# Strip attentions: unused products ahead of each fill of the first batch's prologue and among the first scores

## The chip, the core and the metric

The kernel runs on one core of a Trainium2 chip. The metric is the time of one execution on the device in microseconds (us). The core's engines run side by side, each in its own order: TensorE (PE) does matrix products and transposes and writes them to PSUM banks, VectorE (DVE), ScalarE (ACT) and GpSimd (POOL) do the rest, and semaphores join them. PE's clock is granted at one of two levels, 1.2 GHz (shown as 0.50) and 2.4 GHz (shown as 1.00).

## The reference

`x` is (4, 512, 256) in float32. Eight sublayers follow each other, each as `x = x + f(layernorm(x))`: a wide attention (16 heads of 128), a feed-forward with ternary weights, a differential attention, the same feed-forward again, a splat attention, a mixture of experts, a rotary attention, and the same mixture again. The three attentions that the change touches have 16 heads of width 16 and a causal softmax. Cut to the core:

```
differential: softmax(q1 k1') v - lam * softmax(q2 k2') v, RMS-normed; q = x Wq + bq, 16 heads, two maps
splat:        (1-blend) softmax(q k'/4) v + blend softmax(q k'/4 + splat features of q and k) v
rotary:       softmax(rope(q) rope(k)'/4) v
each:         out = attn @ Wo
```

## The kernel before

The program is a row of stages: `big`, `differential`, `splat`, `moe`, `rope`, `moe`. The stages `differential`, `splat` and `rope` are built by one function, `build_strips`. In differential and splat it also does the feed-forward that stands before the attention.

**Slots.** Every engine walks through the same numbered slots (`first_slot` to `last_slot`), and what it does in a slot is written out ahead of time. Slot 0 is the first scores of the first batch. Slots below 0 are the first batch's prologue.

**Lanes.** A lane is a share of one head's causal 512x512 scores, in blocks of 128 (`QUERY_LANES`): kinds 0 and 1 have 512 columns in one product, or 384 and 128 in two, kind 2 has 256. Four heads' strips lie on the four quarters of the partitions, and neighbouring lanes are of neighbouring heads, so a lane uses 32 of PE's 128 rows, or 16 in splat's first map. Twelve lanes are a unit (one map of four heads): four of kind 0, four of kind 1, four of kind 2. Here the first two kinds are called long, the third short. In slot n, `scores(n)` (L1771 in the profile) makes lane n's scores in one of three banks; VectorE takes their maxima (L2117), and lane n + 3 waits for these. `E_LAG` slots later (30 in differential and splat, 18 in rope) `shifted_scores` (L1789, L1794, L1800) makes the scores again, transposed and with the maximum taken off, in the banks `E_BANKS`; ScalarE takes their exponentials, and later slots sum the values.

**Fills.** All else that PE does goes through two further banks in turn, in an order `plan` of fills, each with its slot: `fT`/`xT` transpose the normed rows (L1677), `fy` is the feed-forward (L1692, L1695), `q`, `k`, `v` (and `qf`, `kf` in splat) are projections (L1671), the strips are transposes again, `top strip` too. A fill waits until the fill two before it has been drained by VectorE or ScalarE, and some wait for more. Every float32 product shows in the trace as two records of PE, a transpose as one. With negative slots there are 13 fills in differential (2 fT, 2 fy, 2 xT, 2 q, k, v, 3 strips), 22 in splat (2 fT, 2 fy, 2 xT, 10 projections, 2 strips, and the second batch's 2 fT and 2 fy), and 10 in rope (2 xT, 6 projections, 2 strips). Between slot 0 and the first shifted scores there are six transposing fills in differential; in splat two transposing fills in slots 12 and 13, a projection in slot 16, and in slots 17 to 29 six projections and three transposing fills; in rope five transposing fills (four before slot 14) and projections in slots 14 and 16.

PE's loop per slot is: scores, shifted scores, values, then the slot's fills. Before the first loop of differential and splat, `make_ffn_weights` stands (L1654, L1658).

Of the kernel before, what the change touches and what calls it, by code (L numbers as in the profile page):

```python
# [15 lines left out]
P = 128  # L16
# [1368 lines left out]
S_BANKS, E_BANKS, M_BANKS = (0, 1, 2), (3, 4, 5), (6, 7)  # L1385
# [9 lines left out]
def build_strips(c, kind, ins):  # L1395

    nc = c.nc
# [12 lines left out]
    E_LAG = span + 6  # L1410
# [5 lines left out]
    def batch_slot(b):  # L1416
        return b * per_batch * LANES
# [12 lines left out]
    for b in range(B):  # L1430
        start = batch_slot(b)
# [34 lines left out]
    def due(slot):  # L1466
        return [f[1:] for f in plan if f[0] == slot]
# [47 lines left out]
    def after(eng, counter, n):  # L1515
        eng.wait_ge(counter.sem, counter.at(0, n))

    with ExitStack() as ctx:
# [92 lines left out]
        def m_bank(n):  # L1611
            return c.bank[:, M_BANKS[n % 2], :]

        def wait_drained(eng, *fill):
            n = number[fill]
            after(eng, m_drained[owner(fill[0])], drains_up_to(n))
# [17 lines left out]
        def _(pe):  # L1634
            def make_feature_weights():

                for n in ("wq_out", "wk_out", "blocks"):
                    after(pe, loaded[n], 16)
                for side in range(2):
                    for k in range(KD):  # L1640
                        for half in range(KD):
                            at = k * D + half * P
                            last = nc.tensor.matmul(c.bank[:, side, at:at + P],
                                                    w_out["wq_out" if side == 0 else "wk_out"][:, half, k * P:(k + 1) * P],
                                                    held["blocks"][:, half, :], start=True, stop=True)
                after(pe, per_splat_ready, 1)
                last = nc.tensor.matmul(c.bank[:, 2, 0:3 * P], c.all_ones[:, :], on_diagonal[:, :, :].rearrange("p a b -> p (a b)"),
                                        start=True, stop=True)
                last.then_inc(feature_w_filled.sem, 1)
# [107 lines left out]
            def scores(lane):  # L1757

                u, lane_kind, j = unit_of(lane)
                b, g, m = group_of(u)  # L1760
                if lane % span == 0:
                    wait_drained(pe, "k strip" if kind != "differential" else "k2 strip", b, g)
                if lane >= len(S_BANKS):
                    after(pe, max_ready, lane - len(S_BANKS) + 1)
                rows = strip_rows(j, m)
                s = b * NG + g
                bank = c.bank[:, S_BANKS[lane % len(S_BANKS)], :]
                queries = strip["q"][:, s % strip["q"].shape[1], :]
                keys = strip["k2" if m and kind == "differential" else "k"][:, s % 3, :]
                for i, at in QUERY_LANES[lane_kind]:  # L1770
                    last = nc.tensor.matmul(bank[:, at:at + (i + 1) * P], queries[rows, i * P:(i + 1) * P],  # L1771
                                            keys[rows, 0:(i + 1) * P], start=True, stop=True)
                last.then_inc(s_filled.sem, 1)

            def shifted_scores(lane):

                u, lane_kind, j = unit_of(lane)
                b, g, m = group_of(u)
                if lane % span == 0:
                    wait_drained(pe, f"{topped} top strip", b, g)  # L1780
                if lane >= len(E_BANKS):
                    after(pe, exp_done, lane - len(E_BANKS) + 1)
                rows = slice(STRIP * j, STRIP * (j + 1))
                s = b * NG + g
                bank = c.bank[:, E_BANKS[lane % len(E_BANKS)], :]
                for i, at in KEY_LANES[lane_kind]:
                    for part in range(NT):
                        first = at + part * STRIP
                        nc.tensor.matmul(bank[:, first:first + STRIP], future[rows, part, :], eye[rows, :],  # L1789
                                         start=(at == 0 and part == 0), stop=False, skip_group_check=True)  # L1790
                queries = top_strip[:, s % 2, :]
                if kind == "splat":
                    for i, at in KEY_LANES[lane_kind]:
                        nc.tensor.matmul(bank[:, at:at + T - i * P], minus[rows, m, :], queries[rows, i * P:T],  # L1794
                                         start=False, stop=False, skip_group_check=True)
                    queries = strip["q"][:, s % 3, :]
                keys = strip["k2" if m and kind == "differential" else "k"][:, s % 3, :]
                rows = strip_rows(j, m)
                for i, at in KEY_LANES[lane_kind]:
                    last = nc.tensor.matmul(bank[:, at:at + T - i * P], keys[rows, i * P:(i + 1) * P],  # L1800
                                            queries[rows, i * P:T], start=False, stop=True, skip_group_check=True)
                last.then_inc(e_filled.sem, 1)

            def values(bank, b, part, tiles):

                u = b * per_batch + part
                g = part // maps
                for i in tiles:
                    for j in range(HG):
                        last = nc.tensor.matmul(bank[STRIP * j:STRIP * (j + 1), i * P:T],  # L1810
                                                v_rows[:, b % 2, i, (g * HG + j) // kv_repeat, :],
                                                pT[:, u % 2, j, KEY_AT[i]:KEY_AT[i] + T - i * P],
                                                start=(i == 0), stop=(i == NT - 1))
                return last
# [5 lines left out]
            for slot in range(first_slot, last_slot + 1):  # L1820
                if kind == "splat" and slot == batch_slot(0) + MOMENTS:
                    make_feature_weights()
                if slot == E_LAG:
                    if kind == "splat":
                        after(pe, minus_made, 2)
                    if make_masks:
                        after(pe, eye_ready, 1)
                        after(pe, future_loaded, future_loaded.per)
                if 0 <= slot < lanes:
                    scores(slot)  # L1830
                if 0 <= slot - E_LAG < lanes:
                    shifted_scores(slot - E_LAG)
                u, at = divmod(slot - V_LAG, LANES)
                if at == 0 and 0 <= u < units:
                    n = number[("values", *divmod(u, per_batch))]
                    assert plan[n - 2][0] < slot
                    wait_drained(pe, *plan[n - 2][1:])
                    after(pe, exp_done, LANES * (u + 1))
                    values(m_bank(n), *divmod(u, per_batch), range(1))
                for f in due(slot):  # L1840
                    fill(*f)

        @block.scalar
# [1145 lines left out]
```

## Time and profile before

| what | value |
|---|---|
| median of 3 runs | 3735.81 us (3734.43 to 3746.81) |
| profiled execution, its own time | 3743.37 us |
| its span, first to last instruction | 3741.7 us |
| mean granted clock of PE | 0.935 |
| PE busy, share of the span | 95% |
| VectorE, ScalarE, GpSimd busy | 47%, 29%, 7% |
| first scores to first shifted scores: differential, splat, rope | 918.0 to 954.0, 1568.9 to 1611.2, 2826.3 to 2853.1 us |

The median is over whole runs; the trace comes from one further execution. Times inside the trace count from the span's start. A busy PE is not PE at its peak: a record counts the same at half clock and at full, and with 16 rows or 128.

### The profile page before, as it was taken

To read this page: it belongs to the slowest core of one execution; us is meant where nothing else is said; L and a number is where in the kernel's file an instruction comes from. 1 tells how busy PE (TensorE), PEld (TensorE's weight loads), DVE (VectorE), ACT (ScalarE), POOL (GpSimd) and SP (SyncE) were. 2 spreads that over 40 slices of the span, in tenths; PEclk is the share of its full clock that TensorE was granted. 3 is DMA by queue.
4 is the path that set the end of the run, shared out by engine and by line. 5 is a ranking of instruction groups with operands and counts; after the bars stand their busy time and mean duration, and the time that the engine had idled before them with its cause. 6 is when DMAs were issued, how large, how long until landed. Compare 5 with 4: busy or idle time off the path is not lost. (4 is left out here: it accounts for less than half of the span.)

```text
span 3741.7 us, 59202 instructions
## 1 busy us (share of the span) xinstructions
PE 3553.9 (95%) x23550; PEld 2146.0 (57%) x23550; DVE 1748.4 (47%) x5751; ACT 1090.5 (29%) x2235; POOL 258.4 (7%) x311
## 2 busy tenths in 40 slices
PE   8999999997999998799999988999989998899998
PEld 5666666664656565466566654444446665444444
DVE  4454544444556462555454523333336554333333
ACT  2333333331345353144444431000003443100000
POOL 0000000001021121011010010000000000000000
PEclk9999999997899997789897879999998998999999
DMA  2111111110000000000000010122210001112221
GB/s 70 44 43 46 45 44 44 46 44 18 1 2 2 2 2 1 23 1 2 1 2 1 2 55 11 32 45 32 33 21 1 2 2 55 11 32 45 32 33 31
DMA packets 32865, 89.64 MB, mean 24 GB/s; under 512 B 6005, under 2 KB 9717, under 8 KB 30329
## 3 DMA queue, kind: packets, MB, share of 16 engines
q1 hardware_dynamic: 29160, 76.38, 8.8%
q0 software_dynamic: 3472, 9.97, 0.9%
q8 instruction: 169, 2.77, 0.3%
q14 instruction: 64, 0.52, 0.0%
HBM read 67.33 MB, written 2.10 MB: 19 GB/s over the span
## 5 line engine op out<-in xcount | busy, mean ns | idle before, releaser
L2117 DVE CUSTOM_DVE_ANT_0 splat_added<-bank,strip_mask 128x384 f32<-128x384 f32 (+3 forms) x512 | 231.3, 488 | 237.9 <-PE bank L1771 236.4
L2117 DVE CUSTOM_DVE_ANT_0 differential_added<-bank,strip_mask 128x384 f32<-128x384 f32 (+3 forms) x512 | 231.9, 487 | 154.6 <-PE bank L1771 148.3
L1771 PE MATMUL bank<-splat_k_strip,splat_q_strip 32*128 32x128 f32 (+7 forms) x1024 | 296.4, 522 | 6.6 <-DVE splat_tops L2117 6.6
L1800 PE MATMUL bank<-splat_q_strip,splat_k_strip 16*128 16x512 f32 (+7 forms) x1024 | 293.4, 492 | 0.0
L1771 PE MATMUL bank<-differential_k_strip,differential_q_strip 32*128 32x512 f32 (+3 forms) x1024 | 268.0, 492 | 11.5 <-DVE differential_q_rows L2117 10.7
L1800 PE MATMUL bank<-differential_top_strip,differential_k_strip 32*128 32x512 f32 (+3 forms) x1024 | 272.8, 481 | 0.0
L587 DVE COPY big_pT<-bank 128x128 f32<-128x128 f32 (+3 forms) x256 | 125.5, 490 | 311.3 <-PE bank L420 310.2
L1876 ACT ACTIVATE splat_pT<-bank 128x512 f32<-128x512 f32 (+1 forms) x384 | 189.6, 524 | 250.1 <-PE bank L1800 247.9
L1789 PE MATMUL bank<-strip_eye,strip_future 32*128 32x32 bf16 x5120 | 255.6, 175 | 0.8 <-ACT differential_pT L1876 0.2
L2641 ACT ACTIVATE moe_silu<-bank 128x512 f32<-128x512 f32 x64 | 38.2, 597 | 739.0 <-PE bank L2536 739.0
L397 PE MATMUL bank<-x_normed_T,big_w 128*128 128x512 f32 x512 | 246.1, 604 | 0.7 <-ACT x_normed_T L241 0.7
L1876 ACT ACTIVATE differential_pT<-bank 128x512 f32<-128x512 f32 (+1 forms) x384 | 185.3, 524 | 209.0 <-PE bank L1800 208.2
L526 ACT ACTIVATE big_probs<-bank,big_neg_max 128x128 f32<-128x128 f32 (+3 forms) x256 | 134.4, 527 | 364.8 <-DVE big_neg_max L574 364.8
L2529 PE MATMUL bank<-moe_xeT,moe_w 128*128 128x512 f32 x512 | 236.8, 605 | 0.0
L1771 PEld LDWEIGHTS bank<-splat_k_strip,splat_q_strip 32*128 32x128 f32 (+1 forms) x1024 | 155.6, 210 | 86.1 <-issue 49.8
L1789 PEld LDWEIGHTS bank<-strip_eye,strip_future 32*128 32x128 bf16 x5120 | 179.4, 92 | 20.1 <-issue 5.9
L2794 DVE SCALAR_TENSOR_TENSOR x_resid<-bank,moe_share,x_resid 128x256 f32<-128x256 f32 x256 | 106.2, 477 | 180.2 <-PE bank L2574 180.2
L1771 PEld LDWEIGHTS bank<-differential_k_strip,differential_q_strip 32*128 32x128 f32 x1024 | 140.3, 196 | 75.4 <-DVE differential_q_rows L2117 36.0
L409 PE MATMUL bank<-big_kT,big_qT 128*128 128x128 f32 (+3 forms) x512 | 177.5, 442 | 0.0
L1800 PEld LDWEIGHTS bank<-splat_q_strip,splat_k_strip 32*128 32x128 f32 (+1 forms) x1024 | 164.8, 205 | 21.0 <-issue 2.5
L2529 PEld LDWEIGHTS bank<-moe_xeT,moe_w 128*128 128x128 f32 x512 | 92.0, 189 | 139.6 <-issue 139.6
L428 PE MATMUL bank<-big_pT,big_v 128*128 128x512 f32 (+3 forms) x512 | 154.9, 447 | 12.8 <-DVE big_pT L587 12.5
(379 smaller groups left out, 6499.9 us busy)
## 6 DMA issues: line engine op xcount, KB each, us to landing
big_w<-in_big_w SPq DMA_DIRECT2D x64, 449.0 KB, 3.2
moe_w<-in_moe_w SPq DMA_DIRECT2D x16, 1248.0 KB, 5.4
moe_rep<-moe_softT SPq DMA_DIRECT2D x128, 128.0 KB
big_wo<-in_big_wo POOLq DMA_DIRECT2D x64, 128.0 KB, 2.3
moe_sw<-in_moe_shared SPq DMA_DIRECT2D x2, 1088.0 KB, 5.2
out<-x_resid SPq DMA_DIRECT2D x1, 2048.0 KB, 7.5
x_resid<-in_x POOLq DMA_DIRECT2D x1, 1536.0 KB, 8.2
x_resid<-in_x SPq DMA_DIRECT2D x1, 512.0 KB, 3.9
```

Source lines behind the costliest of these rows:

```text
L397: last = nc.tensor.matmul(c.bank[:, (QV, K)[part], :], cols(k), c.xnT[:, k, :], start=(k == 0), stop=(k == KD - 1))
L409: nc.tensor.matmul(c.bank[:, bank, 0:width], qT[:, slot, i * P:width], kT[:, slot, 0:width], start=True, stop=False)
L428: mm = nc.tensor.matmul(c.bank[:, OTB, j * P:T], v[:, slot, j, :], pT[:, slot, j, j * P:T], start=(j == 0), stop=(j == NT - 1))
L526: nc.scalar.activation(probs[:, i, 0:width], c.bank[:, S0 + i % 2, 0:width], ACT.Exp, bias=neg_max[:, slot, i:i + 1], accum_out=total[:, s ...
L587: nc.vector.tensor_copy(pT[:, slot, 0:i + 1, i * P:(i + 1) * P], c.bank[:, TB, 0:(i + 1) * P].rearrange("p (j q) -> p j q", q=P))\
L1771: last = nc.tensor.matmul(bank[:, at:at + (i + 1) * P], queries[rows, i * P:(i + 1) * P], keys[rows, 0:(i + 1) * P], start=True, stop=True)
L1789: nc.tensor.matmul(bank[:, first:first + STRIP], future[rows, part, :], eye[rows, :], start=(at == 0 and part == 0), stop=False, skip_grou ...
L1800: last = nc.tensor.matmul(bank[:, at:at + T - i * P], keys[rows, i * P:(i + 1) * P], queries[rows, i * P:T], start=False, stop=True, skip_ ...
L1876: nc.scalar.activation(pT[:, u % 2, j, LANE_AT[lane_kind]:LANE_AT[lane_kind] + width], c.bank[:, E_BANKS[lane % len(E_BANKS)], 0:width], A ...
L2117: last = nc.vector.tensor_tensor_reduce(scratch, bank[:, at:at + width], mask[:, T - width:T], 1.0, -3e38, ALU.add, ALU.max, top)
L2529: nc.tensor.matmul(c.bank[:, bank, :], cols(e, "w1", start=k * W1 + (i + 1) * P, n=P), xeT[:, u % 2, k, :], start=(k == 0), stop=False)
L2794: last = nc.vector.scalar_tensor_tensor(xs, c.bank[:, Y + t // 2, t % 2 * D:(t % 2 + 1) * D], share[:, b * NT + t, e:e + 1], xs, ALU.mult, ...
```

## The change

A helper issues products of the identity with a block of ones, full height, into the last of the `E_BANKS`. Nothing reads the result: the first shifted scores that use this bank come later and start it afresh. In the slots from 0 until before `E_LAG`, two such products come behind the scores; in the slots below 0, three come ahead of each fill, before the fill's own wait.

```diff
@@ -1801,6 +1801,11 @@
                                             queries[rows, i * P:T], start=False, stop=True, skip_group_check=True)
                 last.then_inc(e_filled.sem, 1)
 
+            def keep_busy(n):
+
+                for _ in range(n):
+                    nc.tensor.matmul(c.bank[:, E_BANKS[-1], 0:P], c.ident[:, :], c.all_ones[:, :], start=True, stop=True)
+
             def values(bank, b, part, tiles):
 
                 u = b * per_batch + part
@@ -1837,7 +1842,11 @@
                     wait_drained(pe, *plan[n - 2][1:])
                     after(pe, exp_done, LANES * (u + 1))
                     values(m_bank(n), *divmod(u, per_batch), range(1))
+                if 0 <= slot < E_LAG:
+                    keep_busy(2)
                 for f in due(slot):
+                    if slot < 0:
+                        keep_busy(3)
                     fill(*f)
```

## Rows read from the trace of the kernel before

**Rows 1.** The page: span, engine shares, and slices of PE's clock in tenths.
```profile
span 3741.7 us, 59202 instructions
...
PE 3553.9 (95%) x23550; PEld 2146.0 (57%) x23550; DVE 1748.4 (47%) x5751; ACT 1090.5 (29%) x2235; POOL 258.4 (7%) x311
...
PEclk9999999997899997789897879999998998999999
```

**Rows 2.** Table by stretch: length, busy us (records) of each engine, clock, DMA.
```profile
920.90:954.00 33.10, 31.75 (x95) 17.43 (x95) 19.20 (x86) 3.51 (x6) 1.01 (x1) 0.50 0.00 0
954.00:961.80 7.80, 7.80 (x36) 4.38 (x33) 1.59 (x9) 0.60 (x1) 0.00 (x0) 0.50 0.01 2
...
1590.60:1611.10 20.50, 20.50 (x93) 13.53 (x92) 11.02 (x43) 6.22 (x9) 0.00 (x0) 1.00 0.00 1
...
883.60:897.50 13.90, 13.14 (x29) 7.60 (x28) 2.59 (x12) 1.28 (x3) 0.00 (x0) 0.52 0.02 4
...
1551.00:1566.00 15.00, 9.78 (x27) 6.19 (x28) 4.93 (x18) 2.34 (x4) 1.01 (x1) 0.50 0.00 1
2805.50:2811.90 6.40, 5.64 (x17) 4.56 (x18) 0.00 (x0) 1.17 (x2) 0.00 (x0) 0.50 0.00 0
...
1572.80:1589.90 17.10, 16.13 (x45) 9.02 (x44) 10.61 (x50) 1.17 (x2) 1.01 (x1) 0.50 0.00 0
```

**Rows 3.** Timeline of PE, differential's first scores: start, us, operation, records, idle before.
```profile
917.98 1.13 PE L1771 MATMUL bank<-differential_k_strip,differential_q_strip 32*128 32x512 f32 x6 [0.73 <-ACT differential_k_strip L1863]
920.01 11.88 PE L1771 MATMUL bank<-differential_k_strip,differential_q_strip 32*128 32x512 f32 x34 [0.90 <-DVE differential_q_rows L2117]
...
946.16 1.11 PE L1677 MATMUL bank<-ident,x_normed 128*128 128x128 f32 x4
947.20 2.07 PE L1771 MATMUL bank<-differential_k_strip,differential_q_strip 32*128 32x512 f32 x2
949.20 1.11 PE L1677 MATMUL bank<-ident,x_normed 128*128 128x128 f32 x4
...
954.04 0.23 PE L1789 MATMUL bank<-strip_eye,strip_future 32*128 32x32 bf16 x2
```

**Rows 4.** Timeline of PE, splat's first scores.
```profile
1568.88 1.13 PE L1771 MATMUL bank<-splat_k_strip,splat_q_strip 16*128 16x512 f32 x6
...
1590.58 1.13 PE L1771 MATMUL bank<-splat_k_strip,splat_q_strip 32*128 32x384 f32 x4
...
1593.29 1.99 PE L1671 MATMUL bank<-splat_wq,x_normed_T 128*128 128x256 f32 x8
1595.21 1.13 PE L1771 MATMUL bank<-splat_k_strip,splat_q_strip 32*128 32x384 f32 x4
1596.27 0.66 PE L1677 MATMUL bank<-ident,splat_k_rows 128*128 128x128 f32 x4
1596.86 0.69 PE L1771 MATMUL bank<-splat_k_strip,splat_q_strip 32*128 32x256 f32 x2
1597.48 1.99 PE L1671 MATMUL bank<-splat_wk,x_normed_T 128*128 128x256 f32 x8
...
1611.18 0.26 PE L1789 MATMUL bank<-strip_eye,strip_future 32*128 32x32 bf16 x4
```

**Rows 5.** Timeline of PE, rope's first scores.
```profile
2826.30 1.13 PE L1771 MATMUL bank<-rope_k_strip,rope_q_strip 32*128 32x512 f32 x6 [0.68 <-ACT rope_k_strip L1863]
...
2839.60 1.22 PE L1771 MATMUL bank<-rope_k_strip,rope_q_strip 32*128 32x256 f32 x2
2840.74 1.12 PE L1677 MATMUL bank<-ident,x_normed 128*128 128x128 f32 x4
...
2853.13 0.26 PE L1789 MATMUL bank<-strip_eye,strip_future 32*128 32x32 bf16 x4
```

**Rows 6.** Timeline of PE, differential's prologue.
```profile
913.42 1.95 PE L1671 MATMUL bank<-differential_wv,x_normed_T 128*128 128x128 f32 x16
915.21 0.60 PE L1677 MATMUL bank<-ident,differential_q_rows 128*128 128x128 f32 x4
```

## The prediction

> **What bounds the kernel now.** I read the page first [rows 1]: TensorE (PE) is busy for 95% of the span, and its granted clock stands at full (2.4 GHz) in most slices and lower in some. With a busy share that high, hardly any wait ahead of PE is left to gain, so what can still be gained lies in the stretches at the lower level, half (1.2 GHz). Then I read a table by stretch [rows 2]. The stretch behind the first scores of differential shows what matters here: from 920.9 to 954 PE is busy 31.75 of 33.1 us and the clock is 0.50. The same happens in splat from 1572.8 to 1589.9. PE is the bound there; it has work and runs it at half speed. Last I read PE's timeline through the first scores of the three stages [rows 3 to 5], for two things: what a piece of work costs when it stands alone, and which pieces run beside each other.
>
> The second is what the argument turns on. A lane of scores uses 32 or 16 of the array's 128 rows. From 920.01, 34 records (13 lanes) take 11.88 us at half clock, 0.91 us a lane [rows 3], although one lane alone takes 2.00 us at half clock (947.20 to 949.20). So neighbouring lanes, which stand on different rows, run beside each other. Where a full-height fill stands between two lanes, it starts only when the lane ahead is through, and the next lane waits for it: 946.16, 947.20, 949.20 follow each other without overlap.
>
> **What the change adds.** Nothing is removed and no wait is added. Each product is full height (128 rows, 128 columns, float32), two records. It stands in PE's order and writes a bank that nothing reads before a later score starts it afresh. The count from the code: ahead of the fills with a negative slot, 13 in differential, 22 in splat (four are the second batch's) and 10 in rope, three products each, 135 in all; behind each of the first scores, two in each of 30, 30 and 18 slots, 156 in all. Other engines get nothing new.
>
> *Prices at full clock.* Sixteen records of a 128x128 float32 product take 913.42 to 915.21, 0.112 us each [rows 6]. Two products are four records, 0.45 us back to back. Four transposes of the same shape between two lanes take 1596.27 to 1596.86, 0.59 us [rows 4]; the surplus of 0.14 us is the change from a lane to full height and back. I take 0.60 us for a slot's two products. Beside this row stands a rule of the Trainium skill, TensorEngine Tiling (Array Packing), section Key Properties: to change the tiling mode drains TensorE. It speaks against the change, and the trace agrees with its 0.14 us; without that surplus the sum below would be 78 x 0.15 = 12 us smaller. A lane alone costs 1.06 us (512 columns, or 384 and 128: 1595.21 to 1596.27), or 0.62 us (256 columns: 1596.86 to 1597.48). A projection's fill costs 1.92 us (1593.29 to 1595.21), a transposing fill 0.59 us. So a long slot is 1.66 us, a short one 1.22.
>
> *Prices at half clock.* A lane costs 2.00 us, the four transposes 946.16 to 947.20, 1.04 us, which I take for two products as well [rows 3]; a lane of 256 columns 2839.60 to 2840.74, 1.14 us [rows 5]; a projection's fill I take at twice 1.92, 3.8 us. A long slot is 3.04 us, a short one 2.18.
>
> *The prologues.* Three products are six records, 0.67 us; 45 groups make 30 us at full clock. Those ahead of a wait for VectorE or ScalarE (fT, xT, the first q, the first strip, in rope most projections) lie in that wait; this is about half of them, so some 15 us are exposed. Against that stand the prologue's stretches at half clock, 883.6 to 897.5, 1551 to 1566 and 2805.5 to 2811.9 [rows 2]: 28.6 us of busy PE. Denser work should lift the clock earlier there, as a projection's dense fill ended splat's stretch at half (0.50 to 1589.9, then 1.00 [rows 2]). At full clock 28.6 us would take 14.3. I take the two as equal: 0. The bounds are -14 (all recovered, all products in waits) and +30 (nothing recovered, nothing hidden); I use 10 to either side, since part of both will come.
>
> *Differential's first scores*, slots 0 to 29, if the clock holds at full: 22 long lanes x 1.06 + 8 short x 0.62 = 28.3; 30 pairs of products x 0.60 = 18.0; six transposing fills x 0.59 = 3.5; together 49.8 us. Before they took 917.98 to 954.04, 36.1 us, at half clock but beside each other [rows 3]. So +13.7 us: the doubled clock is more than used up, as each pair of products parts two lanes. What follows, 954 to 961.8, ran at 0.50 with PE busy throughout [rows 2] and would run in half the time: -3.9 us.
>
> *Splat.* Its first twelve lanes use 16 rows, so PE's work is thinner. Before, the clock was at 0.50 from 1572.8, 3.9 us after their start [rows 2, 4]. I take it to fall again after two slots and to return only at the first projection's fill, slot 16, as before. Two slots at full, 3.3; six long slots at half x 3.04 = 18.2; four short x 2.18 = 8.7; slots 12 to 15, 12.2; two transposing fills 2.1; slot 16, 2.00 + 1.04 + 3.8 = 6.8; together 51.3 us, against 1568.88 to 1590.58, 21.7 us: +29.6 us. Slots 17 to 29 at full: nine long lanes 9.5, four short 2.5, thirteen pairs 7.8, six projections 11.5, three transposing fills 1.4; 32.7 us, against 1590.58 to 1611.18, 20.6 us: +12.1 us.
>
> *Rope*, slots 0 to 17 at full: 14 x 1.06 + 4 x 0.62 = 17.3; 18 x 0.60 = 10.8; five transposing fills 3.0; two projections 3.8; 34.9 us, against 2826.30 to 2853.13, 26.8 us [rows 5]: +8.1 us.
>
> *Does the clock hold?* No row shows this mix at full clock. At half, the mix lane, four transposes, lane (946 to 954) is the same work, and the clock stayed at 0.50 through it; so once down it stays down there. At full, lanes with a longer fill between them held 1.00 from 1590.6 to 1611.1 [rows 2]. A slot's mix lies between. For 32-row lanes I take the second row as nearer, since products with a full height come at every slot and PE enters the scores straight from dense fills; for 16-row lanes, with half the rows, the first. The other ends are rivals 1 and 2. What is late in these slots is late at the end: PE's order is fixed and it has no idle time behind to catch up in.
>
> **Sum.** 13.7 - 3.9 + 29.6 + 12.1 + 8.1 + 0 = +59.6 us. The profiled execution took 3743.37 us, 1.67 around the span of 3741.7, and lies 7.6 above the runs' median; so 3803.0 for such an execution, and for the median 3735.81 + 59.6 = 3795.4 us.
>
> **Rivals.**
> 1. *A 32-row stage falls to half clock too.* For it: behind the last strip PE waits about 0.7 us for ScalarE's copy [rows 3, 5] and then begins with a lane, and the clock fell there before. Differential at half: 22 x 2.00 + 8 x 1.14 + 36 x 1.04 = 90.6 us in place of 49.8, and the 3.9 us not gained: +44.7, 3840. Rope, until the projection's fill in slot 14: 14 slots 39.1, four transposing fills 4.2, slot 14 6.8, the rest 7.5; 57.6 in place of 34.9: +22.7, 3818. Both: 3863.
> 2. *Splat holds full clock as well.* Slots 0 to 16: 13 long lanes 13.8, four short 2.5, 17 pairs 10.2, two fills 1.2, one projection 1.9; 29.6 in place of 51.3: 3774. Against it: in the stretch from 920.9 PE was busy nearly throughout and stayed at 0.50 [rows 2]. The rule that would have it so is in the Trainium skill, TensorE: Matmul & The Clock Gate, section Loop structure matters more than you think: matmuls kept back to back stay warm, waits let them go cold. This trace doesn't bear it out for lanes of few rows.
> 3. *Faster: products run beside the lanes*, as lanes do beside each other, at full clock. Then slots cost products and fills alone: differential 21.5 (VectorE, busy 19.2 us of that stretch [rows 2], allows it), splat 34.4 against 42.3, rope 17.6; with the 3.9 that is -14.6 - 3.9 - 7.9 - 9.2 = -35.6, 3700. Against it: transposes and lanes never overlap in [rows 3]. It turns faster where a long slot takes under 1.66 - 0.76 = 0.9 us (59.6 us over 78 slots).
> 4. *No net change*: the prologue recovers its 14 us, splat holds and the change of height is hidden: 3795 - 14 - 22 - 12 = 3747, and a little more brings it level.
>
> **Chances.** Forecast 0.47 (its own range 3781 to 3812); rival 1 0.30 (rope alone 0.12, differential alone 0.10, both 0.08); rival 2 0.14; rival 3 0.05; rival 4 0.04. The range runs from 3768 to 3848: it leaves out both stages at half, rivals 3 and 4. A measurement of this kernel tells 0.3%, 11 us, from no change. Slower 0.91, same 0.04 (rival 4), faster 0.05 (rival 3).
>
> **What would show it.** In the profile after: new rows of the products' line, 582 records, about 0.11 us apart at full clock; lanes in the first slots one by one, with four records between them; the first shifted score of differential some 50 us behind its first score, splat's some 84, rope's 35; clock near 1.00 in differential's and rope's slots, about 0.50 in most of splat's first 16. The prediction is wrong if lanes and products overlap, if the prologues shorten by more than 10 us, or if the slots' costs are absorbed before the end.

## The result, and the profile after

The changed kernel is slower: 3888.44 us, the median of four executions (3878.88 to 3899.29), against 3741.31 of the kernel before beside it on the same chip (3734.43 to 3755.43). The ratio is 1.0389, interval 1.0339 to 1.0439. The forecast was 3795, with a range that ended at 3848. The profiled execution is one of the two shorter of the four, so the pair of traces shows 135.9 of the 147.1 us by which the medians differ; the other 11 are in no trace. The ratios here and below are estimated from the executions and differ a little from the quotients of the medians. An execution over 1.5% above its kernel's fastest counts as slow and is left out of the ratio; among these kernels only two of e2_slots_only are.

The page of the changed kernel (answers to [rows 1]):

```profile
span 3877.6 us, 60366 instructions
...
PE 3710.2 (96%) x24132; PEld 2264.2 (58%) x24132; DVE 1751.8 (45%) x5751; ACT 1090.8 (28%) x2235; POOL 258.4 (7%) x311
```

PE got 582 records more and is 156 us busier; VectorE, ScalarE and GpSimd stayed within 4 us. The span grew by 135.9 us, though 582 records at 0.112 us are only 65 us of work at full clock. PE's share of the span even rose. So the loss isn't a wait that was added: PE was busy for longer, with the products and also with the work that it had before.

To find where, I cut each stage in three by the starts of its records in PE's timeline: the prologue (from the stage's first record to its first score), the first scores (to its first shifted score) and the rest (to its last record). In brackets is the time in which the granted clock stood at 0.50. All in us:

| stage, part | before | after | forecast of after |
|---|---|---|---|
| differential, prologue | 41.4 (30.7) | 41.2 (13.7) | level |
| differential, first scores | 36.2 (33.3) | 90.2 (86.9) | 49.8 |
| differential, rest | 539.7 (89.2) | 537.3 (83.3) | -3.9 |
| splat, prologue | 69.8 (32.8) | 73.9 (22.6) | level |
| splat, first scores | 42.4 (17.1) | 83.8 (47.8) | 84.0 |
| splat, rest | 597.5 (177.5) | 596.8 (177.5) | level |
| rope, prologue | 18.1 (3.6) | 17.2 (0.0) | level |
| rope, first scores | 26.9 (17.1) | 60.4 (54.6) | 34.9 |
| rope, rest | 288.3 (10.2) | 297.4 (34.1) | level |

The three stretches of first scores hold 54.0 + 41.4 + 33.5 = 128.9 of the 135.9 us. The table by stretch shows them (length, busy us of PE, PEld, DVE, ACT and POOL, clock, DMA); it answers to [rows 2]:

```profile
918.10:921.40 3.30, 3.26 (x12) 1.62 (x12) 1.10 (x3) 0.00 (x0) 0.00 (x0) 1.00 0.00 0
921.40:954.00 32.60, 32.60 (x78) 18.84 (x77) 7.23 (x32) 0.00 (x0) 0.00 (x0) 0.50 0.00 1
954.00:1008.30 54.30, 54.30 (x143) 32.33 (x142) 14.44 (x60) 3.51 (x6) 1.01 (x1) 0.50 0.00 0
1008.30:1017.00 8.70, 8.70 (x37) 5.60 (x38) 1.47 (x5) 0.60 (x1) 0.00 (x0) 0.50 0.00 0
1624.60:1628.00 3.40, 3.40 (x13) 1.63 (x12) 1.88 (x4) 0.00 (x0) 0.00 (x0) 1.00 0.00 0
1628.00:1675.80 47.80, 47.80 (x115) 28.13 (x115) 13.17 (x56) 1.17 (x2) 1.01 (x1) 0.50 0.00 1
1675.80:1708.40 32.60, 32.60 (x156) 22.03 (x155) 13.09 (x46) 6.26 (x9) 0.00 (x0) 1.00 0.00 1
2922.70:2925.00 2.30, 2.29 (x8) 1.11 (x8) 0.70 (x2) 0.00 (x0) 0.00 (x0) 1.00 0.00 0
2925.00:2979.70 54.70, 54.70 (x138) 33.05 (x137) 16.02 (x67) 2.92 (x5) 1.01 (x1) 0.50 0.00 1
```

Read PE's busy time against the length and the clock. From the first scores on PE is busy practically without a gap. In all three stages the clock is still full when the scores begin, falls 2.3 to 3.4 us later, and stays at half: for 95.6 us in differential, for 47.8 in splat, for 54.7 in rope. Before, it had been down for 41 us from 920.9 in differential [rows 2].

PE's timeline where differential's and rope's scores begin, with two short slots of differential (start, us, operation, records, idle before); it answers to [rows 3, 5, 6]:

```profile
916.87 0.60 PE L1677 MATMUL bank<-ident,differential_k_rows 128*128 128x128 f32 x4
918.14 1.12 PE L1771 MATMUL bank<-differential_k_strip,differential_q_strip 32*128 32x512 f32 x2 [0.67 <-ACT differential_k_strip L1872]
919.20 0.71 PE L1807 MATMUL bank<-all_ones,ident 128*128 128x128 f32 x4
919.84 1.12 PE L1771 MATMUL bank<-differential_k_strip,differential_q_strip 32*128 32x512 f32 x2
...
921.59 2.07 PE L1771 MATMUL bank<-differential_k_strip,differential_q_strip 32*128 32x512 f32 x2
923.59 1.22 PE L1807 MATMUL bank<-all_ones,ident 128*128 128x128 f32 x4
924.74 2.07 PE L1771 MATMUL bank<-differential_k_strip,differential_q_strip 32*128 32x512 f32 x2
...
945.11 1.22 PE L1771 MATMUL bank<-differential_k_strip,differential_q_strip 32*128 32x256 f32 x2
946.25 1.22 PE L1807 MATMUL bank<-all_ones,ident 128*128 128x128 f32 x4
947.40 1.22 PE L1771 MATMUL bank<-differential_k_strip,differential_q_strip 32*128 32x256 f32 x2
...
2922.71 1.12 PE L1771 MATMUL bank<-rope_k_strip,rope_q_strip 32*128 32x512 f32 x2 [0.67 <-ACT rope_k_strip L1872]
```

The lanes now go one by one. A long slot takes 1.70 us at full clock (918.14 to 919.84) and 3.15 at half (921.59 to 924.74), a short one 2.29 at half. The prologue ends with dense work at full clock, then a wait of 0.67 us for ScalarE's copy, then a lane.

The same view of splat, where its scores begin and where its clock returns (answers to [rows 4]):

```profile
1622.73 1.99 PE L1695 MATMUL bank<-splat_ffn_scaled_w,x_normed_T 128*128 128x256 f32 x8
1624.65 1.12 PE L1771 MATMUL bank<-splat_k_strip,splat_q_strip 16*128 16x512 f32 x2
...
1673.50 3.01 PE L1671 MATMUL bank<-splat_wq,x_normed_T 128*128 128x256 f32 x8
1676.44 1.13 PE L1771 MATMUL bank<-splat_k_strip,splat_q_strip 32*128 32x384 f32 x4
```

Splat enters without any wait. Its clock falls after two slots all the same, and comes back in the fill of slot 16's projection, 51.2 us after the first score.

### The profile page after: what moved, and what is told of

Read it like the earlier page. It is cut to its first block and busy times, and to the rows that moved or that the text cites. A ratio compares the mean times of both kernels' runs of the same rounds, so it can differ in the third digit from the quotient of the medians.

```text
span 3877.6 us, 60366 instructions
## 1 busy us (share of the span) xinstructions
PE 3710.2 (96%) x24132; PEld 2264.2 (58%) x24132; DVE 1751.8 (45%) x5751; ACT 1090.8 (28%) x2235; POOL 258.4 (7%) x311
## 5 line engine op out<-in xcount | busy, mean ns | idle before, releaser
L1771 PE MATMUL bank<-splat_k_strip,splat_q_strip 32*128 32x128 f32 (+7 forms) x1024 | 314.2, 519 | 4.1 <-DVE splat_tops L2126 4.1
L1771 PE MATMUL bank<-differential_k_strip,differential_q_strip 32*128 32x512 f32 (+3 forms) x1024 | 294.0, 495 | 9.5 <-DVE differential_q_rows L2126 8.9
L1789 PEld LDWEIGHTS bank<-strip_eye,strip_future 32*128 32x128 bf16 x5120 | 179.1, 92 | 20.6 <-issue 5.7
L2126 DVE CUSTOM_DVE_ANT_0 rope_added<-bank,strip_mask 128x512 f32<-128x512 f32 (+3 forms) x256 | 116.8, 488 | 121.3 <-PE bank L1771 118.6
```

The costliest lines, as they stand in the source:

```text
L2126: last = nc.vector.tensor_tensor_reduce(scratch, bank[:, at:at + width], mask[:, T - width:T], 1.0, -3e38, ALU.add, ALU.max, top)
```

## The experiments

The loss has two parts that the changed kernel mixes: lanes that are parted by products, and a clock that falls. Theory A, the entry: the clock falls in the 32-row stages because of how PE comes into the scores, with a wait for a copy and then a thin lane; entered densely, the same slots would hold it. Its rival is that the slots' mix can't hold the clock however it is entered. Theory P, the parting: what is left of the price at full clock comes from lanes that no longer run beside each other. Its rival is that the products' own time is the price. The diffs are against the changed kernel, and the times against the kernel before, measured beside each run. Each table row is from one profiled execution; its columns are the three stages' prologues and first scores, cut as above, with the time at half clock in brackets, where it is given.

| kernel | prologues: differential, splat, rope | first scores: differential, splat, rope |
|---|---|---|
| before | 41.4 (30.7), 69.8 (32.8), 18.1 (3.6) | 36.2 (33.3), 42.4 (17.1), 26.9 (17.1) |
| after | 41.2 (13.7), 73.9 (22.6), 17.2 (0) | 90.2 (86.9), 83.8 (47.8), 60.4 (54.6) |
| e1_prologue_only | 41.0, 72.6, 17.7 | 36.0, 43.2, 26.9 |
| e2_slots_only | 41.4, 71.0, 18.1 | 90.5, 83.8, 55.5 |
| e3_bridge | 41.3 (12.8), 73.8 (20.1), 17.8 (0) | 59.1 (19.3), 85.4 (51.2), 35.0 (0) |
| e4_narrow | 41.1 (13.5), 73.4 (21.9), 17.7 (1.1) | 35.2 (18.4), 49.2 (20.5), 28.7 (10.2) |
| e5_third | 41.7 (13.6), 74.4 (21.5), 17.8 (0) | 37.0 (13.9), 54.8 (23.9), 25.4 (3.4) |
| e6_third_noprologue | 41.9 (30.6), 74.8 (43.2), 18.6 (3.6) | 37.2 (14.3), 63.2 (41.0), 25.4 (3.4) |
| e7_third_turns | 39.4 (20.6), 66.9 (22.0), 16.9 (0) | 37.2 (15.1), 63.3 (41.0), 23.8 (0) |
| e8_third_five | 42.0 (30.7), 72.2 (37.2), 18.7 (3.7) | 33.3 (0), 58.5 (20.5), 25.6 (0) |
| e9_chosen | 38.9 (16.7), 64.5 (16.7), 18.7 (4.9) | 33.3 (0), 42.2 (17.1), 23.8 (0) |
| e10_turns_only | 38.3 (16.7), 65.3 (17.9), 18.1 (4.9) | 36.6 (34.4), 42.3 (17.1), 27.0 (17.1) |
| e11_bridge_alone | 41.2 (12.8), 75.3 (22.7), 17.8 (0) | 35.0 (29.3), 43.1 (17.1), 25.9 (13.7) |

**One half of the change at a time.** e1_prologue_only leaves out the slots' products, e2_slots_only those of the prologues:

```diff
 e1:
-                if 0 <= slot < E_LAG:
-                    keep_busy(2)
 e2:
-                    if slot < 0:
-                        keep_busy(3)
```

> The products ahead of the prologues' fills are kept, those in the first slots are left out. Theory: in the prologues the products' own time and the earlier full clock cancel, so the first scores of differential, splat and rope take 36, 42 and 27 us as before the change, the prologues are within 5 us each of before, and the time is that of before, 3741 us, within 12 us. Rival 1: the clock gained outlasts the products, 3725 us or less. Rival 2: the products are a good part of the loss, 3770 us or more.

> The products in the first slots are kept, those ahead of the prologues' fills are left out. Theory: the whole loss is here. The first scores take 90, 84 and 60 us as in the change, at half clock, and the time is that of the change, 3880 us within 15 us. Rival: without dense fills ahead of them the slots behave otherwise, or the prologue's products are part of the loss, 3850 us or less.

e1: 3758.14 us, against 3750.29 before; ratio 1.0016 (1.0001 to 1.0031). e2: 3879.48, the median of four executions (3822.40, 3879.21, 3879.75 and 3893.03); ratio 1.0269 (1.0175 to 1.0362), from the two shortest. The prologues' products cost little, 0.16%. The loss is in the first scores, which in e1 are those of before and in e2 nearly those of after, over waits of the same length at the entries of differential and rope (0.73 and 0.67 us).

One execution of e2 is 57 us shorter than the next, with a mean granted clock of 0.933 where that one has 0.918. It left no trace, so where it gained isn't known. Executions of one program can thus differ by as much as the effects sought here: e2's interval is too wide to size the loss, and the stage times of the table are of one execution each.

The table by stretch of e1, over differential's first scores:

```profile
917.00:953.00 36.00, 33.74 (x104) 18.57 (x107) 20.75 (x90) 3.52 (x6) 1.01 (x1) 0.54 0.00 1
```

Here 104 records take 36.0 us with the clock mostly at half; in the changed kernel the first scores have some 225, 120 of them the products', and took 90.2.

**The entry.** e3_bridge is the whole change with six more products ahead of slot 0, in the place of the wait for the copy:

```diff
+                if slot == 0:
+                    keep_busy(6)
                 if 0 <= slot < lanes:
                     scores(slot)
```

> The change, and six more products at slot 0 ahead of the first scores, so that PE has full-height work while it would wait for the last strip's copy. Theory A (the entry): the clock fell because PE came into the slots over a wait and a lane; bridged, differential and rope hold full clock through their slots, their first scores take 30 x 1.70 less the short lanes, about 51 us, and 36 us in place of 90 and 60, and the time is 3888 - 39 - 4 - 24 = 3821 us. Splat, with lanes of 16 rows, falls all the same. Theory B (the mix): lane and two products don't hold full clock however PE comes in; 90 and 60 us, 3888 us.

3834.97 us (3827.03 to 3847.74), ratio 1.0238 (1.0201 to 1.0274): 84.7 us over the kernel before in place of 147.1; the 3821 us expected under theory A were not reached. First the table by stretch of e3, over differential's and rope's first scores, then PE's timeline at the entry:

```profile
921.00:956.80 35.80, 35.80 (x163) 22.18 (x162) 16.88 (x75) 1.76 (x3) 1.01 (x1) 1.00 0.00 1
956.80:976.00 19.20, 19.20 (x51) 11.34 (x51) 4.31 (x16) 1.76 (x3) 0.00 (x0) 0.50 0.00 0
...
2905.00:2935.70 30.70, 30.70 (x151) 20.15 (x151) 17.14 (x75) 2.93 (x5) 1.01 (x1) 1.00 0.00 1
```

```profile
915.59 1.50 PE L1807 MATMUL bank<-all_ones,ident 128*128 128x128 f32 x12
917.02 1.12 PE L1771 MATMUL bank<-differential_k_strip,differential_q_strip 32*128 32x512 f32 x2
...
918.72 1.12 PE L1771 MATMUL bank<-differential_k_strip,differential_q_strip 32*128 32x512 f32 x2
```

The transposing fill's last records run into the twelve records of the bridge, and these into the lane; the wait is filled. In rope the clock then stays full through all the first scores, and they take 35.0 us, where the prediction had 34.9 for that case. In differential it stays for 39.8 us in the very slots that ran at half in the changed kernel, at the 1.70 us that they cost at full. So theory A holds for rope, and for differential up to 956.8. There the clock falls with no wait and no other work than in the slots ahead; why it falls there is open, and the first scores take 59.1 us, not the 51 expected. The bridge also does two things at once: it fills the wait, and it adds twelve records of dense work. No run parts the two. Splat, whose entry had no wait to fill, is where it was. And with the clock at full in rope, the first scores are still 8.1 us longer than before: that is the other part of the loss.

**The parting.** e4_narrow has the slots' products on 32 rows of a quarter that belongs to another head than the lanes beside them, in three banks in turn; the last four slots' products stay at full height, and the prologue is that of the change:

```diff
-            def keep_busy(n):
+            def keep_busy(n, rows=slice(0, P), bank=E_BANKS[-1]):
...
-                    nc.tensor.matmul(c.bank[:, E_BANKS[-1], 0:P], c.ident[:, :], c.all_ones[:, :], start=True, stop=True)
+                    nc.tensor.matmul(c.bank[:, bank, 0:P], c.ident[rows, :], c.all_ones[rows, :], start=True, stop=True)
...
-                    keep_busy(2)
+                    if slot < E_LAG - 4:
+                        there = (2, 3, 0, 2)[slot % HG]
+                        keep_busy(2, slice(STRIP * there, STRIP * (there + 1)), E_BANKS[{2: 0, 3: 1, 0: 2}[there]])
+                    else:
+                        keep_busy(2)
```

> In the first slots, but for the last four ahead of the first shifted scores, each product stands on 32 of the 128 rows, those of another head than the lane's, and writes one of three banks in turn; prologue as in the change. Theory P (parting): the loss comes from full-height products that part neighbouring lanes; on 32 rows lanes run beside each other and beside the products again, and differential's first scores take 40 to 55 us at half clock in place of 90, the time is about 3790 us. Rival Q (own time): the products' own 0.85 us a slot at half clock on PE is what costs; differential's first scores stay over 75 us, the time over 3850 us.

3763.06 us, ratio 1.0035 (1.0012 to 1.0058): as many products, and nearly the whole price gone. PE's timeline of e4, the first slots of differential, the wait in which its clock falls, and two of the last four slots:

```profile
917.56 0.69 PE L1771 MATMUL bank<-differential_k_strip,differential_q_strip 32*128 32x512 f32 x1 [0.67 <-ACT differential_k_strip L1876]
917.57 0.37 PE L1807 MATMUL bank<-all_ones,ident 32*128 32x128 f32 x1
917.58 0.69 PE L1771 MATMUL bank<-differential_k_strip,differential_q_strip 32*128 32x512 f32 x1
917.59 0.71 PE L1807 MATMUL bank<-all_ones,ident 32*128 32x128 f32 x7
...
934.80 0.79 PE L1771 MATMUL bank<-differential_k_strip,differential_q_strip 32*128 32x256 f32 x1 [1.79 <-DVE differential_q_rows L2130]
...
945.48 2.07 PE L1771 MATMUL bank<-differential_k_strip,differential_q_strip 32*128 32x384 f32 x4
947.48 1.22 PE L1807 MATMUL bank<-all_ones,ident 128*128 128x128 f32 x4
948.50 1.06 PE L1677 MATMUL bank<-ident,differential_q_rows 128*128 128x128 f32 x4
949.49 2.07 PE L1771 MATMUL bank<-differential_k_strip,differential_q_strip 32*128 32x384 f32 x4
```

At 917.56 two lanes' and two products' records start within 0.03 us: a narrow product runs beside the lanes. From 939 to 952, in one and the same execution, the full-height products part the lanes again, and at half clock a slot with its fill takes 4.01 us (945.48 to 949.49). Theory P holds: differential's first scores take 35.2 us with 18.4 at half, where the rival had over 75. The Trainium skill, TensorE: Matmul & The Clock Gate, section Part 3: Packing small matmuls — row/col tiling, says that products of few rows run at once where each lies in a row group of its own. These starts agree. The clock of e4 narrows theory A: PE enters with the same wait of 0.67 us, and the clock stays full for 16.8 us, until it falls at 934.3, in a wait of 1.79 us for VectorE. So the wait by itself doesn't bring the clock down: with lanes and products side by side behind it, the clock held at first.

**Parting only every third lane.** Four kernels have the bridge of e3 and products behind every third slot alone, so that three lanes run together:

```diff
-                if 0 <= slot < E_LAG:
-                    keep_busy(2)
+                if 0 <= slot < E_LAG and slot % 3 == 2:
+                    keep_busy(3)                      # e8: 5
                 for f in due(slot):
-                    if slot < 0:                      # e5: as in the change; e6 and e8: left out
+                    if slot < 0 and f[0] in ("fT", "xT"):                  # e7
                         keep_busy(3)
```

> The change with six products ahead of slot 0 (as in e3_bridge) and three products only behind every third of the first slots, so that three lanes still run beside each other between two groups. If parting the lanes is the rest of the price and the clock holds once entered at full, three lanes and a group cost about 1.9 us together (the lanes 1.1, the products 0.8): differential's first scores 26 to 31 us (before 36.0), rope's 22 to 24 (26.9), splat's 35 to 39 (42 to 43), the time 10 to 25 us under the kernel before. If the clock needs products behind every slot, it falls within the scores again: 40 to 50, 30 to 34 and 48 to 55 us, the time 10 to 30 us over the kernel before.

> As e5_third without any product in the prologues. If the prologues' products do nothing for the time (as e1_prologue_only against the kernel before), this equals e5_third within 10 us and its first scores are as long. If they carry the clock into the first scores, those are longer here than in e5_third by 5 us or more in a stage.

> As e5_third, with products in the prologues only ahead of the transposing fills (fT and xT), which wait for copies. If products ahead of the projections delay these and those ahead of transposing fills lie in waits, the prologues are 2 to 6 us shorter than in e5_third in splat and level elsewhere; if all lie in waits, no difference from e5_third.

> As e6_third_noprologue with five products behind every third slot in place of three: 78 / 3 = 26 groups, 52 products more, at full clock 0.22 us each, 11.6 us. If the clock holds with three already, this is 8 to 13 us slower than e6_third_noprologue; if three are too few to hold it, this one holds it longer and is faster than e6_third_noprologue, above all in splat.

| kernel | us | ratio to before (3752.43) |
|---|---|---|
| e5_third | 3772.01 | 1.0047 (1.0030 to 1.0064) |
| e6_third_noprologue | 3769.72 | 1.0049 (1.0026 to 1.0071) |
| e7_third_turns | 3763.22 | 1.0006 (0.9981 to 1.0031) |
| e8_third_five | 3764.36 | 1.0031 (1.0010 to 1.0053) |

None of the four is below the kernel before; e7's interval holds 1, and one of its ten executions took 3721.09 us. In e5 the result lies between the two theories: rope's 25.4 us is near the first (22 to 24), differential's 37.0 with 13.9 at half between both, and splat's 54.8 and the time 20 us over before are the rival's. In the first three the clock fell within the scores of differential. e6 is within 2.3 us of e5, but splat's first scores are 8.4 us longer in it: by the terms set ahead of the run, the prologue's products would have carried the clock in there. The traces don't show that: the clock fell 5.1 us after splat's first score in e5 and 6.0 in e6, and what differs is how long it stayed down (23.9 and 41.0 us). With five products in place of three the clock held through differential (33.3 us, none at half) and not through splat; with three it fell in differential in all of e5, e6 and e7. e8's median is 5 us under e6's in spite of 52 products more, but their intervals overlap. e7 shows shorter prologues than e5, by 2.3, 7.5 and 0.9 us, with fewer products in them; 2 to 6 in splat alone were expected. The table by stretch of e8, over splat's first scores:

```profile
1564.50:1623.10 58.60, 57.65 (x263) 38.61 (x264) 27.26 (x106) 7.39 (x11) 1.01 (x1) 0.83 0.00 1
```

**The pieces that were shortest, and two controls.** e9_chosen takes for each stage what was quickest; e10_turns_only has only the prologue of e7; e11_bridge_alone has the prologue of the change and the bridge, and no products in the slots:

```diff
 e9:
+                if slot == 0 and kind != "splat":
+                    keep_busy(6)
...
-                if 0 <= slot < E_LAG:
-                    keep_busy(2)
+                if 0 <= slot < E_LAG and slot % 3 == 2 and kind != "splat":
+                    keep_busy(5 if kind == "differential" else 3)
                 for f in due(slot):
-                    if slot < 0:
+                    if slot < 0 and f[0] in ("fT", "xT"):
                         keep_busy(3)
```

> The pieces that were shortest, stage by stage: products in the prologues only ahead of the transposing fills (as in e7_third_turns); in differential six products ahead of slot 0 and five behind every third of the first slots (as in e8_third_five), in rope six and three (as in e7_third_turns), in splat no products among the first scores. If the stages add, each against the kernel before: prologues -2.0, -2.9 and -1.2 us, first scores -2.9, 0 and -3.1, together -12 us, 0.3%: about 3738 where the kernel before has 3750. The rival: what the half clock gives back in one place it takes in the next, and the time is level within 0.15%.

> Products in the prologues ahead of the transposing fills only, none among the first scores. If the shorter prologues of e7_third_turns (39.4, 66.9 and 16.9 us against 41.4, 69.8 and 18.1) are the products' doing, the prologues are that long again and the time is 4 to 8 us under the kernel before, if nothing is given back; if they are the spread of one execution, the prologues are those of before and the time is level within 3 us.

> The change with six products ahead of slot 0 and none in the slots. If the entry alone decides the clock (the wait for the copy of the last strip and a lane first), it stays at full through differential's and rope's first scores without any product in the slots, and these take about 20 to 25 and 17 to 20 us (before 36.0 and 26.9). If the lanes alone cannot hold it, it falls within them all the same, and the first scores take 30 to 36 and 22 to 27 us.

| kernel | us | ratio to before (3752.73) |
|---|---|---|
| e9_chosen | 3729.07 (3722.45 to 3741.38) | 0.9937 (0.9917 to 0.9958) |
| e10_turns_only | 3749.63 | 0.9988 (0.9969 to 1.0008) |
| e11_bridge_alone | 3746.18 | 0.9977 (0.9962 to 0.9993) |

e9 beats both kernels, by 0.63% against the one before. The table by stretch of e9, differential's first scores, the stretch behind them, and rope's first scores:

```profile
918.30:951.60 33.30, 32.97 (x211) 23.27 (x211) 21.19 (x94) 3.51 (x6) 1.01 (x1) 1.00 0.00 1
951.60:960.00 8.40, 8.40 (x79) 5.80 (x78) 3.62 (x14) 1.68 (x3) 0.00 (x0) 1.00 0.01 2
...
2821.30:2845.10 23.80, 22.30 (x131) 15.08 (x131) 18.09 (x79) 2.93 (x6) 1.01 (x1) 1.00 0.00 1
```

The clock stays full through both stages' first scores and the stretch behind. The stages add up to -13.4 us where -12 was expected: -2.5, -5.3 and +0.6 for the prologues, -2.9, -0.2 and -3.1 for the first scores. The median fell by 23.7, more than these explain. The profiled execution can't tell where the rest is: it is the longest of the six of e9, with rope's rest at 297.4 us (34.1 at half) where before has 288.3 (10.2), and its span is only 2.1 us under that of before. So the gain of e9 is shown by the times, and the stages' share in it by single traces.

e10 has the short prologues of e7 again in differential and splat (38.3, 65.3; rope's 18.1 is that of before), so they are the products' doing; the time is 3.1 us lower, less than the 4 to 8 expected, and the interval holds 1. e11 is the control for theory A: its time is 0.2% under the kernel before, but the entry alone doesn't hold the clock. Its timeline of PE at the entry of differential, and its table by stretch behind:

```profile
915.21 1.50 PE L1807 MATMUL bank<-all_ones,ident 128*128 128x128 f32 x12
916.65 1.13 PE L1771 MATMUL bank<-differential_k_strip,differential_q_strip 32*128 32x512 f32 x6
918.68 10.65 PE L1771 MATMUL bank<-differential_k_strip,differential_q_strip 32*128 32x512 f32 x34 [0.90 <-DVE differential_q_rows L2126]
```

```profile
921.00:925.00 4.00, 4.00 (x18) 2.79 (x16) 3.47 (x23) 0.00 (x0) 0.00 (x0) 0.67 0.00 0
```

The entry is as dense as in e3, three lanes run together, then PE waits 0.90 us for VectorE, as before the change [rows 3], and the clock falls at 922.3 and stays at half for 37.6 us. Of these kernels only e8 and e9 kept the clock through all of differential's first scores, and both have the dense entry and products among the lanes.

Put together, the time from the first score of differential or rope to the fall of the clock orders the kernels. With the wait at the entry, and either no products in the slots or full-height ones at each (before, after, e1, e2, e10), it is 2.2 to 3.9 us, in ten traced entries of ten. With the wait and narrow products (e4) it is 16.8 and 10.8. With the bridge alone (e11) it is 5.7 and 5.2. With the bridge and products among the lanes (e3 and e5 to e9) it is 12 us at least, and in six of twelve entries the clock lasts to the first shifted score. So the entry and what follows it both count. In splat, whose scores begin with lanes of 16 rows, the clock fell within 10 us in every kernel.

## Why the prediction was wrong

**The step that failed** is "Does the clock hold?", for 32-row lanes: "products with a full height come at every slot and PE enters the scores straight from dense fills". The second half of that sentence is wrong: PE doesn't enter straight from dense fills, but over the wait of 0.67 us that the prediction itself named under rival 1. The clock fell 3.3 us after differential's first score and 2.3 after rope's. The first half, that products at every slot hold the clock, is borne out in part: with the wait filled (e3) the same slots ran at full clock, rope's to the end, but differential's for 39.8 us alone, so that its first scores took 59.1 us and not 49.8. Why the clock fell there is open.

Rival 1 came true with both stages: it had 90.6 and 57.6 us, the profile shows 90.2 and 60.4. The prediction gave that case 0.08, less than either stage alone (0.10 and 0.12). Yet both stages enter over the same kind of wait [rows 3, 5], and they fell together, in the change and in e2. Rival 1's time for both, 3863, is still 25 us short of the median: 11 of these are in no trace, about 9 are in rope's rest (below), and the median before was itself 5.5 higher beside the changed kernel.

**Count and prices.** 582 records stand at the products' line, as counted. A long slot at full costs 1.70 us (1.66 taken), at half 3.15 (3.04), a short one at half 2.29 (2.18). Two products at half take 1.15, where I had set them level with four transposes at 1.04; that is the difference. Lanes and products don't overlap, as forecast; rival 3 is out.

**Differential**: 49.8 forecast, 90.2 measured. The term was +13.7 and came out as +54.0. In e3, 24 slots at full clock took 38.6 us (917.02 to 955.60), as they would by the prediction's prices: 16 x 1.66 + 8 x 1.22 + 3 transposing fills x 0.59 = 38.1. So for the 24 slots the size was right at the clock that was assumed. The -3.9 behind it didn't come in that way either: that stretch ran at half for 8.7 us more.

**Splat**: +41.7 forecast, +41.4 measured. The clock fell after two slots and came back in slot 16's projection, as forecast. Slots 0 to 16 took 51.8 us (1624.65 to 1676.44; 51.3 forecast), and those behind them 31.9, to the first shifted score at 1708.31 (32.7 forecast). Rival 2 is out.

**Rope**: 34.9 forecast, 60.4 measured, and 35.0 in e3. The clock stayed at half past the first projection's fill, up to the second (2979.7), which is why it is longer than rival 1's 57.6.

**The prologues**: 0 forecast; -0.2, +4.1 and -0.9 measured, +3.0 in all, within the 10 to either side. The two movements behind the zero are there. The time at half fell from 67.1 to 36.3 us, which is worth at most 15.4 (14.3 forecast), and by this reckoning up to 18.4 was paid in work that didn't hide (15 forecast). e7, e9 and e10 show where: without the products ahead of the projections, the prologues of differential and splat are 2 to 3 and 3 to 5 us shorter than before.

**The rest.** Rope's rest grew by 9.1 us with 23.9 us more at half. That stretch has no product of the change in it. Among the variants it ranges from 288.1 us (e7) to 297.4 (e9), though e7 and e9 share their products in rope, so it is probably spread and not the change's. The kernel before has one trace alone, so this isn't shown.

**The rule on warm loops.** The Trainium skill, TensorE: Matmul & The Clock Gate, section Loop structure matters more than you think, has matmuls kept back to back stay warm. In the changed kernel PE was busy in all of 921.4 to 1017.0 and the clock stood at 0.50: the rows don't agree for lanes of few rows. In both the changed kernel and e3 the clock was full when differential's scores began; in e3, entered without the wait, the same back-to-back slots ran at 1.00 for 39.8 us.

## What to carry to other kernels

When an edit is meant to hold a clock, look first at the microseconds in which the work is entered: filling a wait of 0.7 us ahead of lanes that came one at a time made a difference of 56.5 us in two stages here, (90.2 - 59.1) + (60.4 - 35.0). Work put between pieces that run beside each other costs their overlap as well as its own time: a parted lane with its products cost 3.15 us at half clock where a lane had cost 0.91; put it where it shares no row with them, or behind a group of them. Stages that share an entry are likely to share its fate, so most of the chance belongs on all of them failing or none.

## What the runs showed of the hardware that was not expected

- Once at half, the clock stayed there through 87 us of gapless work, a mix that it had run at full for 39.8 us in e3. What it does in a stretch depends on what went before it.
- In e3 it fell at 956.8 within that mix, without a wait; this stays unexplained.
- At half clock undivided lanes are hardly slower than at full clock with products: differential's first scores took 35.0 us in e11 (29.3 at half), and 33.3 in e9, all at full. With the products that held the clock paid for, little was left there of the factor of two.
- Rope's rest, the same code in all these kernels, stood between 10.2 and 34.1 us at half, and was 288.1 to 297.4 us long. And one execution of e2 ran 57 us shorter than the next of the same program, at a higher mean clock.
